# The norm of x on VectorE, transposes with two banks and other turns, and six weight chunks ahead of the first slot

### Which function is being tuned?

```python
xn = layernorm(x)                                  # x: (8, 4096, 1024) f32
# attention branch
q, kv, a = split(rmsnorm(xn, gamma) @ w_qkva.T)    # w_qkva: (3072, 1024)
a = sigmoid(a)
attn = q * scan(state = a * state + kv)            # along the 4096 positions
# feed-forward branch, weights ternary, activations rounded to 8 bits
h = gelu(bitlinear(layernorm(xn), w1, b1))         # 1024 -> 4096
ffn = bitlinear(layernorm(h), w2, b2)              # 4096 -> 1024
out = x + attn + ffn
```

### What was edited?

VectorE does `norm`, for group 0 right after its statistics, for later groups behind the product of slots 4 and 5 and ahead of the scan of slot 6 (one slot later in group 0). The transposed tile has two banks; the small sum of |w| uses a corner of `PS[2]` instead of a bank of its own. The turns are after the first and third matmul block of slot 5 and the first and second of slot 6. ScalarE keeps `xr_out` and starts with a dummy sigmoid. Six chunks instead of four are scaled on VectorE ahead of slot 0.

```diff
-            PT = stA.enter_context(nc.psum_tensor("pt", [128, D], BF16))
-            PM = stA.enter_context(nc.psum_tensor("pm", [128, 2], F32))
+            PT = stA.enter_context(nc.psum_tensor("pt", [128, 2, D], BF16))
+            PM = PS[2]
...
             def _(v):
...
+                def norm(m):
+                    gr, s = divmod(m, 4)
+                    c = 4 * (gr % 2) + s
+                    if m >= 2:
+                        v.wait_ge(s_tr, m - 1)
+                    v.tensor_scalar(QX1[:, m % 2, 0:1024], XB[:, m % 4, :], CA[:, c:c + 1], CB[:, c:c + 1],
+                                    A.mult, A.add).then_inc(s_xr, 1)
...
+                for m in range(4):
+                    norm(m)
                 v.wait_ge(s_kload, 48)
-                for K in (0, 1, 3, 4):
+                for K in (0, 1, 3, 4, 6, 7):
                     wq_item(K)
...
+                    if i + 1 < NG and j == 6 + late:
+                        norm(m0 + 3)
                     v.wait_ge(s_sig, s + 1)
...
-                    if i == 0 and j <= 5:
-                        wq_item(3 * j + 6)
-                        wq_item(3 * j + 7)
+                    if i == 0 and j <= 4:
+                        wq_item(3 * j + 9)
+                        wq_item(3 * j + 10)
...
+                    if i + 1 < NG:
+                        if j == 4 + late:
+                            norm(m0)
+                            norm(m0 + 1)
+                        if j == 5 + late:
+                            norm(m0 + 2)
...
             def _(sc):
                 sc.wait_ge(s_const, 1)
+                sc.activation(SCR[:, :], CST[:, 0:1], ACT.Sigmoid)
...
-                norm(0)
-                norm(1)
-                xr_out(0)
-                norm(2)
-                xr_out(1)
-                norm(3)
-                xr_out(2)
-                xr_out(3)
+                for m in range(4):
+                    xr_out(m)
...
-                    if i + 1 < NG and (j == 5 + late or j == 6 + late):
-                        xr_out(m0 + 2 * (j - 5 - late))
+                    if i + 1 < NG and j == 6 + late:
+                        xr_out(m0 + 1)
                     if s >= 1:
                         atb(s - 1)
                     if i + 1 < NG:
-                        if j == 4 + late:
-                            norm(m0)
-                            norm(m0 + 1)
                         if j == 5 + late:
-                            norm(m0 + 2)
-                            xr_out(m0 + 1)
-                            norm(m0 + 3)
+                            xr_out(m0)
                         if j == 6 + late:
+                            xr_out(m0 + 2)
                             xr_out(m0 + 3)
...
                 def xr_t(m):
                     t.wait_ge(s_xr, m + 1)
-                    if m >= 1:
-                        t.wait_ge(s_xe, m)
+                    if m >= 2:
+                        t.wait_ge(s_xe, m - 1)
...
-                    turn = i + 1 < NG and (j == 5 + late or j == 6 + late)
-                    m0 = 4 * (i + 1) + 2 * (j - 5 - late)
+                    m0 = 4 * (i + 1)
+                    turn = {}
+                    if i + 1 < NG and j == 5 + late:
+                        turn = {0: m0, 2: m0 + 1}
+                    if i + 1 < NG and j == 6 + late:
+                        turn = {0: m0 + 2, 1: m0 + 3}
                     for w in range(2):
                         if s == SUM_SLOT[w] + 2:
                             t.wait_ge(s_wred, w + 1)
+                            t.wait_ge(s_mul, s - 1)
...
-                        if turn and q != 1:
-                            xr_t(m0 + q // 2)
+                        if q in turn:
+                            xr_t(turn[q])
```

More of the change, by code:

```diff
@@ L104, in build_program @@
         s_g1l = SEM("s_g1l")
-        s_vs = SEM("s_vs")
         s_xr = SEM("s_xr")
@@ L125, in build_program @@
         s_mean = SEM("s_mean")
+        s_msc = SEM("s_msc")
         s_l1x = SEM("s_l1x")
@@ L245, in build_program @@
             WRED = S("wred", [128, 2], F32)
+            SCR = S("scr", [128, 1], F32)
             PS = [stA.enter_context(nc.psum_tensor(f"pa{b}", [128, 512], F32)) for b in range(6)]
-            PT = stA.enter_context(nc.psum_tensor("pt", [128, D], BF16))
-            PM = stA.enter_context(nc.psum_tensor("pm", [128, 2], F32))
+            PT = stA.enter_context(nc.psum_tensor("pt", [128, 2, D], BF16))
+            PM = PS[2]
             blkA = stA.enter_context(nc.Block(no_gpsimd_drain=True))
@@ L400, in stats_tail @@
                     v.scalar_tensor_tensor(CB[:, p0:p0 + 4], mean, -1.0, CA[:, p0:p0 + 4], A.mult, A.mult)
-                    v.drain().then_inc(s_vs, 1)
+                    v.drain()
+                def norm(m):
[5 more added lines that the diff above has]
+                                    A.mult, A.add).then_inc(s_xr, 1)
                 def wq_item(K):
@@ L422, in mean_scale @@
                     v.tensor_scalar(SW[:, 2 * w + 1:2 * w + 2], PM[:, w:w + 1], 1.0 / (4096.0 * 1024.0), 1e-5,
-                                    A.mult, A.max)
+                                    A.mult, A.max).then_inc(s_msc, 1)
                     v.drain()
@@ L439, in _ @@
                             round_item(k)
+                    late = 1 if i == 0 else 0
+                    m0 = 4 * (i + 1)
+                    if i + 1 < NG and j == 6 + late:
+                        norm(m0 + 3)
                     v.wait_ge(s_sig, s + 1)
@@ L451, in _ @@
                                     A.mult).then_inc(s_mul, 1)
-                    if i == 0 and j <= 5:
-                        wq_item(3 * j + 6)
-                        wq_item(3 * j + 7)
-                    m0 = 4 * (i + 1)
+                    if i == 0 and j <= 4:
+                        wq_item(3 * j + 9)
+                        wq_item(3 * j + 10)
                     if i == 0:
@@ L500, in xr_out @@
                     sc.activation(XRF[:, gr % 2, :, 128 * s:128 * (s + 1)],
-                                  PT[:, :].rearrange("p (c e) -> p c e", c=8), ACT.Identity).then_inc(s_xe, 1)
+                                  PT[:, m % 2, :].rearrange("p (c e) -> p c e", c=8), ACT.Identity).then_inc(s_xe, 1)
                 def atb(s):
@@ L588, in xr_t @@
                     t.wait_ge(s_xr, m + 1)
-                    if m >= 1:
-                        t.wait_ge(s_xe, m)
+                    if m >= 2:
+                        t.wait_ge(s_xe, m - 1)
                     for c in range(8):
-                        tr = t.transpose(PT[:, 128 * c:128 * (c + 1)], QX1[:, m % 2, 128 * c:128 * (c + 1)],
+                        tr = t.transpose(PT[:, m % 2, 128 * c:128 * (c + 1)], QX1[:, m % 2, 128 * c:128 * (c + 1)],
                                          IDENT[:, :])
@@ L617, in _ @@
                             t.wait_ge((s_sig, s_scan, s_mul)[q], s - 1)
+                        for w in range(2):
+                            if s == SUM_SLOT[w] + 2 and q == 2:
+                                t.wait_ge(s_msc, w + 1)
                         for c in range(8):
```

### What did one profiled run look like?

How to read it: one execution, slowest core, us unless ns; L and a number is a source line. 1 busy time by engine, 2 the same in 40 slices (tenths; PEclk the granted TensorE clock), 3 DMA queues, 4 the chain that set the end, 5 groups by cost and what they waited for, 6 DMA issues and landing times.

```text
span 1386.7 us, 19890 instructions; the slowest of 8 cores (1379.2 to 1386.7 us)
## 1 busy us (share of the span) xinstructions
PE 1294.9 (93%) x6212; PEld 577.2 (42%) x6212; DVE 1024.3 (74%) x1510; ACT 783.8 (57%) x1122; POOL 132.9 (10%) x232
## 2 busy tenths in 40 slices
PE   2889999999986899999999999999999999999994
PEld 1344444444432344444444444444444444444441
DVE  4864776667672678888888788887888788887881
ACT  4578778985851655445554555545554555545530
POOL 3130022101111000001000010000000010000000
PEclk9999999999998999999999999999999999999997
DMA  9899299945848255546764466556867466434625
GB/s 293 252 298 311 77 283 307 275 138 158 237 122 190 80 108 116 98 92 120 127 123 93 101 123 137 101 92 113 120 137 94 93 124 142 88 62 77 88 44 91
DMA packets 253400, 198.49 MB, mean 143 GB/s; under 512 B 211824, under 2 KB 220016, under 8 KB 253040
## 3 DMA queue, kind: packets, MB, share of 16 engines
q0 software_dynamic: 32384, 118.51, 31.8%
q1 hardware_dynamic: 220912, 78.71, 30.0%
HBM read 105.96 MB, written 41.94 MB: 107 GB/s over the span
## 4 chain that ended last, share of the span: by engine, by line
PE 60%; DVE 4%; DMA 2%; ACT 1%; DVEq 1%; issue 1%; SPq 1%; POOL 0%; ACTq 0%; POOLq 0%
PE pp L849 30%; PE p L870 29%; PE pp L845 1%; DMA bl<-ln2b 1%; DVE u L743 1%; DVE ta L745 1%; DVEq L726 1%; DMA atl<-at_scr 1%; ACT qx L811 1%; SPq L693 1%; DVE u L724 0%; DVE outf L766 0%; ACT h L794 0%; DVE outf L768 0%; DVE ta L739 0%
## 5 line engine op out<-in xcount | busy, mean ns | idle before, releaser
L849 PE MATMUL pp<-w1t,xf 128*128 128x512 fp8e4 x2048 | 457.7, 382 | 0.0
L870 PE MATMUL p<-w2f,qx2f 128*128 128x512 fp8e4 x1984 | 435.3, 380 | 4.7 <-DMA qx2f<-qx 4.7
L619 PE MATMUL pa<-xrf,wqt 128*128 128x512 bf16 x1536 | 344.5, 385 | 6.8 <-ACT xrf L500 2.8
L811 ACT ACTIVATE qx<-u,cst,st_s 128x1024 f16<-128x1024 f32 x128 | 148.4, 1230 | 273.8 <-DVEq L751 273.8
L849 PEld LDWEIGHTS pp<-w1t,xf 128*128 128x128 bf16 x2048 | 196.3, 98 | 244.7 <-issue 20.7
L870 PEld LDWEIGHTS p<-w2f,qx2f 128*128 128x128 f16 x1984 | 194.5, 98 | 240.6 <-issue 7.9
L619 PEld LDWEIGHTS pa<-xrf,wqt 128*128 128x128 bf16 x1536 | 150.9, 99 | 187.8 <-issue 18.8
L794 ACT ACTIVATE h<-pp,st_d 128x1024 bf16<-128x1024 f32 x128 | 142.5, 1114 | 130.5 <-PE pp L849 130.5
L724 DVE SCALAR_TENSOR_TENSOR u<-h,ta,g 128x4096 f32<-128x4096 bf16 x32 | 143.3, 4478 | 4.0 <-ACT qx L811 4.0
L803 ACT ACTIVATE sqj<-h 128x1024 bf16<-128x1024 bf16 x128 | 135.3, 1057 | 19.2 <-ACT h L794 0.9
L743 DVE SCALAR_TENSOR_TENSOR u<-u,ta,bl 128x4096 f32<-128x4096 f32 x32 | 143.5, 4485 | 2.7 <-issue 0.4
(11 more groups left out here) (120 smaller groups left out, 884.8 us busy)
## 6 DMA issues: line engine op xcount, KB each, us to landing
wst<-w POOLq DMA_DIRECT2D x44, 512.0 KB, 6.7
xb<-x SPq DMA_DIRECT2D x36, 512.0 KB, 7.9
w2f<-w POOLq DMA_DIRECT2D x32, 512.0 KB, 11.3
out<-xb POOLq DMA_DIRECT2D x32, 512.0 KB, 7.9
out<-outf POOLq DMA_DIRECT2D x32, 512.0 KB, 6.6
xb<-x POOLq DMA_DIRECT2D x28, 512.0 KB, 8.7
at_scr<-atb SPq DMA_DIRECT2D x16, 512.0 KB, 5.9
u<-w POOLq DMA_DIRECT2D x14, 512.0 KB, 7.3
```

Of the source, the lines that this page charges most:

```text
L619: mm = t.matmul(PS[3 * (s % 2) + q][:, :], WQT[:, 3 * j + q, c, :], XRF[:, i % 2, c, :], start=(c == 0), stop=(c == 7))
L811: sc.activation(QX2[:, 1024 * c:1024 * (c + 1)], U2[:, 1024 * c:1024 * (c + 1)], ACT.Identity, bias=CST[:, 2:3], scale=ST_S2[:, r:r + 1]). ...
L849: mm = t.matmul(o[h], XF1[:, r, k, :], W1T[:, k, 1024 * c + 512 * h:1024 * c + 512 * (h + 1)], start=False, stop=(k == 7))
L870: mm = t.matmul(P[:, 512 * h:512 * (h + 1)], QX2F[:, r, k, :], W2T[:, k, 512 * h:512 * (h + 1)], start=(k == 0), stop=(k == 31))
```

### What were the times without the change?

| | before |
|---|---|
| median of 3 runs | 1388.15 us (1386.2 to 1389.69) |
| the profiled execution's own time | 1388.25 us |
| its span, slowest core | 1386.7 us |
| cores of that execution | 1379.2 to 1386.7 us |
| PE busy | 1294.9 us (93%) |
| DVE (VectorE) busy | 1024.3 us (74%) |
| ACT (ScalarE) busy | 783.8 us (57%) |
| chain that ended last | PE 60%, DVE 4%, DMA 2%, ACT 1% |

### What was predicted before the run?

TensorE was taken to set the end in the attention part, idle mostly while waiting for tiles of x to be normalised, turned and copied. Gains of 5.5 + 1.5 + 8 - 2 = 13 us gave 1375 us, range 1365 to 1383.

### Faster or slower?

New time over old: 1.0028, so close to no change.

The changed kernel took 1392.69 us (median of 11 runs, 1390.85 to 1394.04), the kernel before 1388.76 us in the same comparison. The ratio is 1.0028, 95% interval 1.0018 to 1.0039: the change made the kernel slower by about 4 us, where 13 us less were forecast.

What follows compares the result with a forecast made beforehand.

Steps and rivals of the forecast that it cites:

- The start: Group 0: VectorE norms as soon as its scales are written, so projection matmuls begin near 24 instead of 29.56: minus 5.5 us.
- the late turn: Group 0: two chunks scaled ahead spare VectorE 2.4 before the first turn of the next group; gain perhaps 1.5 us.
- A norm on VectorE: Cost of one norm on VectorE: near the 749 ns of the scaling of the same size.
- 8 of 16 us of waits: Later groups: without norms ScalarE fits under TensorE in groups with weight jobs; 8 of 16 us of TensorE waits credited.
- minus 2 for new waits on VectorE: Later groups: 2 us taken off the gain, as VectorE does norms behind its scans, statistics and rounding.
- The strongest way to be slower: VectorE's order becomes the bound, 28 later norms (21 us) on the path, about 1399 us; chance of slower 0.04.

### Why was the prediction wrong?

The main cause: the norms of a group's first two tiles were put behind the scan and product of slot 4 in VectorE's order, and VectorE lags so far that it reaches them only after TensorE wants them. At one such place TensorE had finished the first block of slot 5 at 199.67 us, VectorE began the scan of slot 4 at 199.86, and the norms came at 202.12. TensorE stood still for 3.5, 3.5, 2.4 and 7.5 us before the first turn of the last four groups, and behind 30 of these 32 waits (four on each of the 8 cores) a turn and two blocks took 5.3 to 6.8 us instead of 3.9, at a lower clock. With only these two norms moved ahead of that scan the kernel took 1373.15 us instead of 1392.69.

- The start was forecast to save 5.5 us, and the first projection matmul came 5.4 us earlier (median of the cores). Right, in size and mechanism. But that this lead would reach the end was wrong: 0.6 us of it were left at the first turn of the next group. With the earlier start and two banks, but the later norms and turns as before, 2.9 us were left there (median of six cores), and that kernel took 1378.0 us against 1389.5 before.
- In group 0 another 1.5 us were forecast from the late turn, with two chunks less for VectorE, the slower engine there. Instead 4.9 us were lost up to the first turn of the next group. The scales of the next group were written by 66.56 us, 8.4 us after TensorE had run out of work at 58.14; the norm began at 69.12, behind the scan and product of slot 5. So TensorE, fed earlier, had 12.04 us to wait instead of 5.37, most of it for VectorE's work ahead of the scales and 2.6 us by the order. Its mean clock between 60 and 80 us was 0.66 instead of 0.83. With all later norms one place earlier 10.2 us of this wait remained.
- A norm on VectorE was put at 749 ns and took 805. The difference, 28 x 56 ns = 1.6 us of VectorE in the later groups, is small beside the waits.
- In the later groups 8 of 16 us of waits were credited because ScalarE would fit under TensorE without the norms. ScalarE did: its busy time from 200 to 260 us fell from 50.72 to 43.04 us. The step that failed is "minus 2 for new waits on VectorE, which now does the norms behind its scans, statistics and rounding". By the forecast 16 - 8 + 2 = 10 us of waits would have been left; from 90 to 395 us TensorE waited 18.8 us for the norms on VectorE alone, where the kernel before had waited 16.2 us before its turns (10.4 for copies, 5.8 for norms). The term that was set at 2 used up the whole credit and more.
- The clock was missing from the sum altogether. From 170 to 320 us TensorE was idle for 10.3 us in the kernel before and for 10.3 in the changed one (150 less 139.7 busy). Before, the waits there were of 1.6 us and less and the mean clock was 1.00; after, they came mostly in pieces of 3.5, 3.5 and 2.4 us and it was 0.97. Behind the wait of 3.51 us the granted clock was 0.67 for 5.2 us, a mean between the two levels of 1.2 and 2.4 GHz, and the two blocks up to the next turn took 5.14 us instead of 3.45. So this wait of 3.5 us cost 5.2. The Trainium skill, "TensorE: Matmul & The Clock Gate", Part 1, states that an idle array falls back to 1.2 GHz and a busy one gets 2.4; this core's windows agree, with 0.67 behind the wait and 1.00 on either side. It is no fixed price, though: on core 5 of the same execution the same wait of 3.51 us was followed by a granted clock of 1.00 and two blocks in 3.45 us.
- The strongest way to be slower was named: VectorE's order. It was priced as all 28 norms on the path, 21 us, which gave 1399 us, and slower as a whole got a chance of 0.04. The direction came, but not by that sum: what counted was not how long the norms are but what stands ahead of the first two. In the kernel before, one row was there to see it: the norms on ScalarE waited 15.5 us for VectorE's scales, so VectorE was late with the group's statistics already. A norm placed one scan and one product later had to be later still. The Trainium skill, "PSUM — Partial Sum Buffer", section "Engine vs sequencer instructions", calls the queues of ScalarE and VectorE strict FIFO; the trace agrees, with the norm at 202.12 behind a scan whose turn came at 199.86, while TensorE waited from 199.67.

Two other explanations were tried. That VectorE has too much work for any order to help falls: the same work with all later norms one place earlier took 1371.8 us (one execution). In group 0 it is true in part: most of the wait of 12.04 us there was for VectorE's work ahead of the scales. That the new turns or banks cost the time falls as well: they stay in the kernel of 1373.15 us, and the later norms put on VectorE in the kernel before, with the old turns and one bank, already cost 10.7 us (1400.2 us). The order on ScalarE is as touchy as that on VectorE: with the new turns and the later norms back on ScalarE, where the norm of tile 3 stood ahead of the copy of tile 1, the kernel took 1393.7 us, with waits of 1.8 to 3.2 us at the fourth turns of groups 4 to 7. Which order on ScalarE would be best for the new turns was not tried.

Two things stay open. What decides whether a slow stretch follows a wait, no run isolates. And between the last projection matmul and the first of the feed-forward part the medians of the cores lie 11.4 us apart before and 12.7 after. These 1.3 us no run isolates either.

### What carries over to other kernels?

Where work moves to another engine that works in order, its place in that engine's order can decide more than its duration, as here: ask what stands ahead of it at the moment its consumer wants it, and how far that engine already lags. Put what feeds the bottleneck engine right behind the instruction that makes it possible, ahead of work whose consumer still has slack. A start that feeds TensorE earlier saves only what the next engine in line can follow: of 5.4 us here 0.6 were left at the first turn of the next group. And count a long wait of TensorE with its aftermath: one wait of 3.5 us here cost 5.2, while the same 10.3 us of idle time in waits of 1.6 us and less, from 170 to 320 us of the kernel before, came with a clock of 1.00.

### What did the runs show of the hardware?

The slow stretch behind a wait was not expected. After the wait of 3.51 us the 5.2 us that followed had a granted clock of 0.67, and after the wait of 7.47 us the windows of the changed kernel show this:

```profile
331.00:351.80 20.80, 13.33 (x61) 5.88 (x60) 18.25 (x46) 12.77 (x15) 3.39 (x7) 0.90 0.73 196
351.80:358.60 6.80, 6.53 (x23) 3.05 (x25) 3.29 (x5) 3.09 (x3) 0.00 (x0) 0.56 0.89 283
358.60:364.00 5.40, 5.21 (x42) 3.01 (x42) 4.82 (x7) 2.89 (x4) 0.00 (x0) 1.00 0.29 98
```

For 6.8 us the clock was 0.56, then 1.00 again. After the wait of 0.61 us at the same turn, with the norms moved, it was 1.00. TensorE counts as busy in these slow stretches (6.53 of 6.80 us), so the lost time does not show as idle time in the busy rows, only in the clock column and in the pace: from the turn at 351.86 to the next at 358.62 are 6.76 us, where a turn and two blocks take 3.89 at full clock (111.31 to 115.20).

The length of the wait alone does not tell whether the slow stretch comes. In the changed kernel it followed 30 of the 32 waits before the first turns of groups 4 to 7, also those of 2.4 us. Core 5 is the exception, with two waits; this is one of them, as long as the one shown above:

```profile
205.58 0.61 PE L594 MATMUL pt<-ident,qx 128*128 128x128 bf16 x8 [3.51 <-DVE qx L409]
206.02 3.62 PE L629 MATMUL pa<-xrf,wqt 128*128 128x512 bf16 x16
209.47 0.61 PE L594 MATMUL pt<-ident,qx 128*128 128x128 bf16 x8
```

From 205.60 to 211.00 us the granted clock of this core was 1.00. With all later norms one place earlier, the wait of 3.2 us before the first turn of group 7 was followed by the usual 3.9 us for a turn and two blocks on 4 of the 8 cores, and by 5.2 to 5.6 us on the others.
